# Deformable-convolution block: VectorE sums the four weighted corners, and TensorE handles two taps at a time

### What is the reference?

```python
x = x + _L0_conv_ref(_gn(x), ...)   # 1x1 conv to 128 channels, 3x3 depthwise conv with kernels made from the
                                    # image, y * tanh(softplus(y)), 1x1 conv back to 64 channels
x = x + _L1_conv_ref(_gn(x), ...)   # modulated deformable 3x3 conv, then 1x1 conv, batch norm, silu
# inside _L1_conv_ref:
offset = _conv2d(x, w_off, b_off)
mask = jax.nn.sigmoid(_conv2d(x, w_mask, b_mask))
val = gather(iy0, ix0) * (wy0 * wx0)[:, None] + gather(iy0, ix0 + 1) * (wy0 * wx1)[:, None] + gather(iy0 + 1, ix0) * (wy1 * wx0)[:, None] + gather(iy0 + 1, ix0 + 1) * (wy1 * wx1)[:, None]
val = val * mask[:, None]
xd = jnp.einsum('bikhw,oik->bohw', val, w_def.reshape(C2, c, KK))
cat = jnp.concatenate([xd, offset, mask], axis=1)
z = jnp.einsum('bihw,oi->bohw', cat, w_1x1[:, :, 0, 0]) + b_1x1[None, :, None, None]
```

### Which lines change?

VectorE gets a second operation for each tap, a tensor_reduce that adds the four weighted corners of a pixel and writes 64 channels into one half of a tile `pairs` that holds two taps side by side; the sum of the ninth tap goes to `single`, where two tiles of pixels lie side by side. TensorE transposes one 128-column tile for two taps, ScalarE copies one bank for two taps, and one matmul multiplies both taps. The ninth tap is copied into partitions 0 to 63 of `cat`, under which the offsets and masks now lie, and one matmul takes all 105 partitions. The gather of a tap waits for VectorE's sum of that tap in the group before; the indices of a group are copied by one ScalarE instruction into one of two buffers, a group ahead. The staging tile of the table, `stg`, shares its buffer with `uc` where it had its own.

```diff
 KERNEL_STEPS = 7 + PE_TAPS
+PAIRS = KK // 2
+GROUPS = PAIRS + 1
+COPIES = GROUPS + 1
 
...
         w_1x1a = sb("w_1x1a", [C, C])
-        w_cat = sb("w_cat", [128, C])
+        w_last = sb("w_last", [C + OM, C])
...
-        w_tap = sb("w_tap", [128, KK, C])
+        w_pair = sb("w_pair", [128, PAIRS, C])
...
-        yc = sb("yc", [128, 2, CH])
...
-        stg = yc
+        stg = uc
...
-        ixu = sb("ixu", [128, KK, TILES], I32)
+        w_def = wgt[:, :, :, :, :].rearrange("p g k t d -> p (g k t d)")[0:C, 0:KK * C]
+
+
+        ixu = sb("ixu", [128, 2, KK, TILES], I32)
         gat = sb("gat", [128, KK, TILES * 2 * REC])
-        val = sb("val", [128, 3, CH])
+        pairs = sb("pairs", [128, PAIRS, TILES, 2 * C])
+        single = sb("single", [128, TILES // 2, 2 * C])
+        val = sb("val", [128, 2, CH])
         oc = sb("oc", [C, CH])
...
-                with pool.Fori(0, NCH) as g:
-                    for k in range(KK):
-
-                        held(pool, "pool", ixu_done, (b * NCH + g) * KK + (k + 1))
-                        for t in range(TILES):
-                            pool.indirect_dma_start(gat[:, k, t * 2 * REC:(t + 1) * 2 * REC], None, table_rows,
-                                                    bass.IndirectOffsetOnAxis(ixu[:, k, t:t + 1], 0)).then_inc(gathered[k], 16)
+                with pool.Fori(0, NCH // 2) as two:
+                    for i in range(2):
+                        q = b * NCH + two * 2 + i
+                        held(pool, "pool", ixu_done, q + 1)
+                        for k in range(KK):
+
+                            held(pool, "pool", summed, q * KK + (k + 1))
+                            for t in range(TILES):
+                                pool.indirect_dma_start(gat[:, k, t * 2 * REC:(t + 1) * 2 * REC], None, table_rows,
+                                                        bass.IndirectOffsetOnAxis(ixu[:, i, k, t:t + 1], 0)).then_inc(gathered[k], 16)
...
-            pe.sem_inc(z_mm, 3)
+            pe.sem_inc(tap_mm, GROUPS)
+            pe.sem_inc(z_mm, 2)
...
+            def transposes(q, p):
+
+                pe.wait_ge(summed, q * KK + (KK + min(2 * p + 2, KK)))
+                pe.wait_ge(tap_done, q * COPIES + (2 if p == 0 else p + 1))
+                for t in range(TILES if p < PAIRS else TILES // 2):
+                    m = pe.transpose(tap_ps[p % 2][:, t * 128:(t + 1) * 128], pairs[:, p, t, :] if p < PAIRS else single[:, t, :], ident[:, :])
+                m.then_inc(tap_mm, 1)
+
+            def product(b, g, p):
+
+                q = b * NCH + g
+                if p == 0:
+                    held(pe, "pe", zs_done, q + 1)
+                if p == PAIRS:
+                    held(pe, "pe", cat_done, (b + 1) * NCH)
+                pe.wait_ge(tap_done, q * COPIES + (p + 3 if p < PAIRS else COPIES + 2))
+                if p < PAIRS:
+                    pe.matmul(z_ps[0:C, :], w_pair[:, p, :], val[:, p % 2, :], start=(p == 0), stop=False).then_inc(z_mm, 1)
+                else:
+                    pe.matmul(z_ps[0:C, :], w_last[:, :], cat[0:C + OM, b % 2, span(g)], start=False, stop=True).then_inc(z_mm, 1)
+
             def sample(b, g, lo=0, hi=KK):
 
                 q = b * NCH + g
-                u0 = q * KK
-                if lo == 0:
-                    held(pe, "pe", zs_done, q + 1)
-                    held(pe, "pe", cat_done, (b + 1) * NCH)
-                    pe.matmul(z_ps[0:C, :], w_cat[:, :], cat[:, b % 2, span(g)], start=True, stop=False)
-                for k in range(lo, hi + (hi == KK)):
-                    if k < KK:
-                        pe.wait_ge(scaled, u0 + (k + 1))
-
-                        pe.wait_ge(tap_done, u0 + (2 if k == 0 else k + 1))
-                        for t in range(TILES):
-                            for d in range(2):
-                                o = t * 2 * REC + d * REC
-                                m = pe.matmul(tap_ps[k % 2][:, t * 128:(t + 1) * 128], gat[:, k, o:o + REC],
-                                              ident[:, :], start=(d == 0), stop=(d == 1), is_transpose=True)
-                        m.then_inc(tap_mm, 1)
-                    if k > 0:
-                        pe.wait_ge(tap_done, u0 + (k + 2))
-                        pe.matmul(z_ps[0:C, :], w_tap[:, k - 1, :], val[:, (k - 1) % 3, :],
-                                  start=False, stop=(k == KK)).then_inc(z_mm, 1)
+                for k in range(lo, hi):
+                    if k % 2 == 0 and k > 0:
+                        transposes(q, k // 2 - 1)
+                        if k > 2:
+                            product(b, g, k // 2 - 2)
+                    if k == KK - 1:
+                        transposes(q, PAIRS)
+                        product(b, g, PAIRS - 1)
+                        product(b, g, PAIRS)
...
-                act.activation(cat[0:OM, n % 2, bass.ds(s * (2 * CH), 2 * CH)], omc[:, :, :].rearrange("p j c -> p (j c)"), ACT.Copy).then_inc(cat_done, 2)
+                act.activation(cat[C:C + OM, n % 2, bass.ds(s * (2 * CH), 2 * CH)], omc[:, :, :].rearrange("p j c -> p (j c)"), ACT.Copy).then_inc(cat_done, 2)
...
-                u0 = q * KK
                 if indices and lo == 0:
                     held(act, "act", math, (b + indices) * MATH_STEPS)
+                    held(act, "act", gathered[KK - 1], q * (16 * TILES))
+                    act.activation(ixu[:, bass.ds((q + 1) % 2, 1), :, :].rearrange("p o k t -> p (o k t)"),
+                                   idx[:, bass.ds((q + 1) % (2 * NCH), 1), :, :].rearrange("p o k t -> p (o k t)"), ACT.Copy).then_inc(ixu_done, 1)
                 for k in range(lo, hi):
-                    act.wait_ge(tap_mm, u0 + (k + 1))
-                    act.wait_ge(z_mm, u0 + (k + 1))
-                    act.activation(val[:, k % 3, :], tap_ps[k % 2][:, :], ACT.Copy).then_inc(tap_done, 1)
-                    if indices:
-                        act.activation(ixu[:, k, :], idx[:, bass.ds((q + 1) % (2 * NCH), 1), k, :].rearrange("p o t -> p (o t)"), ACT.Copy).then_inc(ixu_done, 1)
+                    if k % 2 == 0 and k > 0:
+                        p = k // 2 - 1
+                        act.wait_ge(tap_mm, q * GROUPS + (GROUPS + p + 1))
+                        act.wait_ge(z_mm, q * GROUPS + (p + 1))
+                        act.activation(val[:, p % 2, :], tap_ps[p % 2][:, :], ACT.Copy).then_inc(tap_done, 1)
+                    if k == KK - 1:
+                        act.wait_ge(tap_mm, q * GROUPS + 2 * GROUPS)
+                        for h in range(2):
+                            act.activation(cat[0:C, b % 2, span(g)].rearrange("p (t h x) -> p t h x", h=2, x=128)[:, :, h, :],
+                                           tap_ps[PAIRS % 2][C * h:C * h + C, 0:CH // 2].rearrange("p (t x) -> p t x", x=128), ACT.Copy).then_inc(tap_done, 1)
                 if hi < KK:
                     return
-                act.wait_ge(z_mm, u0 + (KK + 3))
+                act.wait_ge(z_mm, q * GROUPS + (GROUPS + 2))
...
+            dve.sem_inc(summed, KK)
...
+            def add_corners(q, k):
+
+                p, half = k // 2, k % 2
+                if half == 0:
+                    held(dve, "dve", tap_mm, q * GROUPS + (p + 1))
+                total = pairs[:, p, :, half * C:half * C + C] if p < PAIRS else single[:, :, :].rearrange("p t (h c) -> p (t h) c", h=2)
+                dve.wait_ge(scaled, q * KK + (k + 1))
+                dve.tensor_reduce(total, gat[:, k, :].rearrange("p (t d c) -> p t c d", t=TILES, d=4),
+                                  mybir.AxisListType.X, ALU.add).then_inc(summed, 1)
+
             def sample(b, g, lo=0, hi=KK):
 
                 q = b * NCH + g
@@ -898,6 +933,10 @@
                     wk = wgt_ps[:, k * TILES * 4:(k + 1) * TILES * 4]
                     dve.wait_ge(gathered[k], q * (16 * TILES) + 16 * TILES)
                     dve.tensor_tensor(patch, patch, wk.unsqueeze(2).to_broadcast([128, TILES * 4, C]), ALU.mult).then_inc(scaled, 1)
+                    if k > 0:
+                        add_corners(q, k - 1)
+                    if k == KK - 1:
+                        add_corners(q, k)
```

More of the change, by code:

```diff
@@ L162, in build @@
         wgt = sb("wgt", [128, 2 * NCH, KK, TILES, 4])
-        w_def = wgt[:, :, :, :, :].rearrange("p g k t d -> p (g k t d)")[0:C, 0:KK * HID].rearrange("p (k o) -> p k o", k=KK)
-        ixu = sb("ixu", [128, KK, TILES], I32)
+        w_def = wgt[:, :, :, :, :].rearrange("p g k t d -> p (g k t d)")[0:C, 0:KK * C]
+        ixu = sb("ixu", [128, 2, KK, TILES], I32)
         gat = sb("gat", [128, KK, TILES * 2 * REC])
-        val = sb("val", [128, 3, CH])
+        pairs = sb("pairs", [128, PAIRS, TILES, 2 * C])
+        single = sb("single", [128, TILES // 2, 2 * C])
+        val = sb("val", [128, 2, CH])
         oc = sb("oc", [C, CH])
@@ L210, in build @@
         wgt_done = sem("wgt_done")
```

(27 more changed lines are left out.)

### Where does the old version spend its time?

One profiled execution on the slowest core, in us unless ns is written; L12 is line 12 of the kernel. 1 busy time (PEld: TensorE's weight loads), 2 busy tenths in 40 slices (PEclk: granted clock), 3 DMA queues, 4 the chain that ended last, 5 costly groups with the idle time before them and its releaser, 6 DMA issues.

```text
span 7438.0 us, 64460 instructions
## 1 busy us (share of the span) xinstructions
PE 4817.7 (65%) x16130; PEld 2191.7 (29%) x16130; DVE 2844.2 (38%) x3678; ACT 1996.4 (27%) x4101; POOL 4455.0 (60%) x4615
## 2 busy tenths in 40 slices
PE   5666676666757657675675666657566675766644
PEld 2232232322323323232332333323223332322322
DVE  4433424334243442524434344343433424344212
ACT  3232232322323223232222322223222232322211
POOL 0666656556656665656566566656566655666665
PEclk8787787777878778787787877778777777877867
DMA  2233233332333323333232332323333233333322
GB/s 71 91 92 104 85 95 99 91 99 88 97 96 94 103 89 99 92 93 99 86 109 89 93 100 89 105 85 94 97 91 105 89 95 97 95 97 92 97 91 84
DMA packets 307527, 698.39 MB, mean 94 GB/s; under 512 B 81553, under 2 KB 148881, under 8 KB 304849
## 3 DMA queue, kind: packets, MB, share of 16 engines
q0 software_dynamic: 221184, 604.27, 26.8%
q1 hardware_dynamic: 86043, 90.53, 5.0%
HBM read 639.23 MB, written 55.25 MB: 93 GB/s over the span
## 4 chain that ended last, share of the span: by engine, by line
PE 34%; another core or an unknown queue 30%; issue 20%; ACT 9%; DVE 6%; DVEq 1%; ACTq 0%; SPq 0%; DMA 0%
PE tap_ps L472 9%; PE z_ps L477 9%; PE yo_ps L444 3%; PE om_ps L444 3%; PE tr_ps L406 2%; DVE gat L900 2%; PE z_ps L463 2%; ACT val L651 2%; PE om_ps L406 2%; ACT n_z L658 1%; DVE tr_ps L796 1%; PE xh_ps L396 1%; ACT ixu L653 1%; PE xh_ps L383 1%
## 5 line engine op out<-in xcount | busy, mean ns | idle before, releaser
L346 POOL DMA_INDIRECT gat<-patch_table,ixu x4608 | 4440.5, 964 | 2962.2 <-issue 1485.4
L477 PE MATMUL z_ps<-val,w_tap 128*64 128x512 f32 x2304 | 1557.2, 766 | 1437.0 <-ACT val L651 1014.9
L472 PE MATMUL tap_ps<-ident,gat 128*128 128x128 f32 x9216 | 1550.3, 322 | 657.3 <-DVE gat L900 352.4
L651 ACT ACTIVATE val<-tap_ps 128x512 f32<-128x512 f32 x1152 | 684.5, 595 | 3976.5 <-remote 2534.6
L472 PEld LDWEIGHTS tap_ps<-ident,gat 128*128 128x128 f32 x9216 | 1261.9, 166 | 1582.2 <-issue 1130.0
L900 DVE TENSOR_TENSOR gat<-gat,wgt_ps 128x1024 f32<-128x1024 f32 x1152 | 1360.1, 1213 | 145.5 <-DMA gat<-patch_table,ixu 106.1
L477 PEld LDWEIGHTS z_ps<-val,w_tap 128*64 128x64 f32 x2304 | 260.9, 159 | 1816.2 <-ACT val L651 1173.4
L906 DVE SCALAR_TENSOR_TENSOR n_z<-n_z 64x512 f32<-64x512 f32 x128 | 87.5, 684 | 1704.2 <-ACT n_z L660 936.7
L463 PE MATMUL z_ps<-cat,w_cat 128*64 (+1 forms) x256 | 217.0, 944 | 263.1 <-ACT n_z L658 192.7
L796 DVE SCALAR_TENSOR_TENSOR tr_ps<-xh,kb,tr_ps 128x512 f32<-128x512 f32 x372 | 279.4, 751 | 243.6 <-PE tr_ps L406 155.0
L796 DVE SCALAR_TENSOR_TENSOR om_ps<-xh,kb,om_ps 128x512 f32<-128x512 f32 x372 | 279.5, 751 | 241.1 <-PE om_ps L406 148.1
(11 more groups left out here) (153 smaller groups left out, 3039.5 us busy)
## 6 DMA issues: line engine op xcount, KB each, us to landing
gat<-patch_table,ixu POOLq DMA_INDIRECT x4608
xb<-in_x SPq DMA_DIRECT2D x32, 1024.0 KB
patch_table<-rec SPq DMA_DIRECT2D x256, 128.0 KB
out<-oc SPq DMA_DIRECT2D x128, 128.0 KB
patch_table<-np SPq DMA_DIRECT2D x3, 1430.0 KB
kg_w<-in_kg_w SPq DMA_DIRECT2D x1, 576.0 KB, 6.5
patch_table<-rec_l SPq DMA_DIRECT2D x16, 32.0 KB
grid<-in_grid SPq DMA_DIRECT2D x1, 288.0 KB, 6.6
```

The source lines that it names most:

```text
L346: pool.indirect_dma_start(gat[:, k, t * 2 * REC:(t + 1) * 2 * REC], None, table_rows, bass.IndirectOffsetOnAxis(ixu[:, k, t:t + 1], 0)).th ...
L472: m = pe.matmul(tap_ps[k % 2][:, t * 128:(t + 1) * 128], gat[:, k, o:o + REC], ident[:, :], start=(d == 0), stop=(d == 1), is_transpose=True)
L477: pe.matmul(z_ps[0:C, :], w_tap[:, k - 1, :], val[:, (k - 1) % 3, :], start=False, stop=(k == KK)).then_inc(z_mm, 1)
L651: act.activation(val[:, k % 3, :], tap_ps[k % 2][:, :], ACT.Copy).then_inc(tap_done, 1)
```

### What were the times without the change?

| | before |
|---|---|
| time, median of 3 runs (lowest to highest) | 7429.4 us (7428.94 to 7471.45) |
| time of the profiled execution | 7439.95 us |
| its span | 7438.0 us |
| its mean granted TensorE clock | 0.772 |
| PE (TensorE matmul) busy | 4817.7 us (65%), 16130 instructions |
| DVE (VectorE) busy | 2844.2 us (38%), 3678 instructions |
| ACT (ScalarE) busy | 1996.4 us (27%), 4101 instructions |
| POOL (GpSimd) busy | 4455.0 us (60%), 4615 instructions |
| chain that ended last | PE 34%; another core or an unknown queue 30%; issue 20%; ACT 9%; DVE 6% |

### What was predicted before the run?

The prediction took GpSimd's ring of gathers as the bound: 5926 us of gathers and issue, plus 1476.8 us of waiting, about 1290 us of it winnable. Winning some 800 gave 7430 - 800 = 6630 us, range 6200 to 7150.

### Did it help?

Run time went up by 7.6%.

| | before | after |
|---|---|---|
| time, median of 10 runs each, on one chip | 7451.62 us (7428.94 to 7471.45) | 8016.5 us (7988.24 to 8044.22) |
| ratio | | 1.0759, 95% interval 1.0734 to 1.0784 |
| span of the profiled execution | 7438.0 us | 8019.0 us |
| mean granted TensorE clock | 0.772 | 0.638 |

The change makes the kernel 7.6% slower, 565 us. From the page of the changed kernel: busy time of each engine, the granted TensorE clock in 40 slices, the chain that ended last by engine, and groups of instructions (busy, mean ns of one | idle time before them and what ended most of it).

A forecast was written before the change was run, and what follows sets the result against it.

The forecast's parts named there:

- The ring of gathers bounds the kernel, and GpSimd waits 1477 us for the index copy: GpSimd's 4608 gathers with issue: 5926 us; 1476.8 us waiting for ScalarE's index copy, about 1290 us of it winnable.
- The change cuts the way of a tap to VectorE alone: A tap's way back to its buffer: no longer through TensorE's transposes, ScalarE's bank copy and the index copy.
- the sign of the trouble: On a tap's way back to its buffer, ScalarE stands still for 9 us at a time, no releaser named.
- 1152 sums at 1.2 us, 1380 us: Added sums on VectorE, each priced like the product; VectorE's work goes from 2844 to some 4200 us.
- PE falls from 4818 to about 2750 us: TensorE's busy time falls by that much, so what still makes VectorE wait comes sooner too.
- Some 800 us of 1290 come back: Winnable GpSimd wait: some 800 us won, as VectorE still waits in groups carrying the depthwise conv.
- The way to the other side: VectorE's sum takes 2.4 us through its 64-element stride, kernel about 7520 us; slower by over 1%: chance 0.12.

### Why was the prediction wrong?

It forecast 6630 us, some 800 us faster; measured were 8016.5 us, 565 us slower, outside its range.

**The main cause.** TensorE's counts reach the other engines late while GpSimd issues gathers without a pause, and these then wait up to 31 us for work that is done. The kernel before held its gathers back once TensorE and ScalarE were a group behind, since each tap's gather waited for them, and most of the longer late stretches ended in such a pause. The change makes the gathers wait for VectorE's sum alone, and GpSimd runs on through such a stretch. What shows that the missing wait is the cause: one wait added to the changed kernel, by which a tap's gather waits until TensorE has transposed the pair of the group before, with all work as it was, brought it from 1.0759 to 1.0113 (1.0083 to 1.0144) times the kernel before, some 480 us (0.0646 of 7451.62). What shows that late counts carry it: ScalarE's longest wait for the offsets fell with it from 31.0 to 18.9 us and the group of 36 gathers that runs beside them from 80.8 to 61.0 us; of the late stretches over 10 us, 40 of 51 ended in a pause of the gathers before the change, 25 of 72 after it and 60 of 82 with the added wait. And with a quarter of the gathers and all work of the three other engines, the waits without a named releaser fell from 27% of the chain to none. Their total is not what costs: ScalarE has as much of them with the added wait (2347 us) as without (2358 us), in shorter pieces.

**"The ring of gathers bounds the kernel, and GpSimd waits 1477 us for the index copy": right.** The wait of the gathers is still where the time is lost, 2029 us after the change.

**"The change cuts the way of a tap to VectorE alone", counted as pure gain: the step that failed.** The prediction took the waits through TensorE and ScalarE for cost only. It had the sign of the trouble before it, ScalarE idle for 9 us with no releaser, and took it for something that belonged to ScalarE and would leave the path with it. It stayed: waits without a named releaser are 27% of the chain (30% before), with ScalarE idle for up to 31.0 us. The count that let the gather go on had a second use, as a brake.

**"1152 sums at 1.2 us, 1380 us": mis-sized.** They took 1.88 us each, 2173 us. The 1.2 us were taken from the product, which reads as many elements. The Trainium skill, in "VectorE: DVE Perf Modes", section "The perf-mode tier table", puts f32 `tensor_tensor` and `tensor_reduce` in one speed class, 1x; by the class alone 1.2 us would be the estimate for both. Measured were 1.21 and 1.88 us for 1024 elements, and the measurement decides; whether the stride of 64 elements or the reduction makes the difference, no run here shows. What the sum costs depends on the brake: with three quarters of each sum left out (0.41 us) the changed kernel stayed at 1.055 to 1.063 times the kernel before, 100 to 160 us less; with the added wait the same cut took off 342 us, from 7614 to 7272 us.

**"PE falls from 4818 to about 2750 us": mis-sized.** It fell to 3395 us. The mean granted clock was 0.638 and not 0.772, so that TensorE, with less to do, was for longer at the lower of its two levels (1.2 and 2.4 GHz); a transpose took 402 ns on average for 322, a product 897 for 766. This wasn't the main cost: at a granted clock of 0.643 the kernel with the added wait took only 1% longer than the kernel before.

**"Some 800 us of 1290 come back": at most a third of it is there.** With three quarters of each sum left out and the added wait the time was 0.9655 of the kernel before, 267 us faster on that chip. With the whole sum and the added wait nothing comes back, 1.0113.

**The way to the other side** was a sum of 2.4 us and 7520 us. The sum came to 1.88, and the time went further for another reason, which no rival in the prediction had.

**Rivals that fell.** VectorE's own work for the sums: cutting each from 1.88 to 0.41 us took back only 1.3 to 2.1 of the 7.6 per cent. The one index copy for a group, in ScalarE's order, ended 569 us of the gathers' waits. With the copy moved to GpSimd the wait was gone and the ratio was 1.0773 (1.0732 to 1.0815), as with the change itself.

**What stays open.** Why the counts come late isn't shown. Work isn't slowed: in a stretch in which the count came some 38 us late, TensorE went through 12 matmuls in 5.35 us. That agrees with the Trainium skill, "SBUF — State Buffer", section "SBUF: two separate sides", by which a DMA and a compute engine don't slow each other through their ports. The brake need not come from TensorE: with a fixed pause of 1.8 us before each tap's four gathers, no wait was left without a named releaser, and ScalarE never stood idle for more than 0.1 us in front of a tap bank whose transposes had ended, though all gathers and their 604.27 MB remained. So the late counts go with gathers that follow each other without a pause, and not with their number or bytes over the whole run; whether within such a burst the issue on GpSimd or the traffic holds the counts wasn't tried. That pause made GpSimd the limit, and the kernel took 8180.67 us (1.0973); a shorter pause wasn't tried. In the changed kernel 47 of the 72 late stretches over 10 us ended while gathers were still being issued; what ended those isn't known. And no run adds the sum to the kernel before, so what it costs there, with all the old waits, isn't shown.

### What carries over to other kernels?

Before you free a gather from a wait on a slow engine, ask what else that wait does: it may be the brake that keeps a long burst of gathers from holding up everybody's counts. Where many waits have no named releaser, compare the end of the work with the moment at which its count rises, and see whether they part only while one queue issues. Price a new operation from a row of the same operation and the same stride, not from one that reads as much.

### What did the runs show of the hardware that I had not expected?

TensorE's counts were recorded late by over 4 us for 22% (before) and 34% (after) of those given within 1.3 us of a gather's issue, and for none of 90 and 294 given over 5 us after the last one. It takes a dense issue: with one gather a tap and not four, 1 of 745 was late, and with a pause of 1.8 us after every four gathers ScalarE waited at most 0.1 us for its copies of the tap banks once TensorE had ended them.

Late counts come in a bunch: after 28.71 us of waiting, five of them within 2.4 us.

A wait more made a kernel 6% faster (1.0759 to 1.0113, each against the kernel before on the same chip), and a sum cut to a fifth of its time gained 100 to 160 us without that wait and 342 us with it.
